# Routing weights multiplied into silu on GpSimd, ahead of VectorE's gate product

**Profiler page.** How to read it: one execution, slowest core, us unless ns; L and a number is a source line. 1 busy time by engine, 2 the same in 40 slices (tenths; PEclk the granted TensorE clock), 3 DMA queues, 4 the chain that set the end, 5 groups by cost and what they waited for, 6 DMA issues and landing times.

```text
span 284.8 us, 4492 instructions
## 1 busy us (share of the span) xinstructions
PE 280.5 (98%) x1276; PEld 233.8 (82%) x1276; DVE 168.8 (59%) x265; ACT 112.3 (39%) x221; POOL 109.1 (38%) x75
## 2 busy tenths in 40 slices
PE   8999999999999999999999999999999999999995
PEld 8888888888888888888888888888888888888884
DVE  1798655666655456665545566655545666555674
ACT  2868542344444222444432234444322344443340
POOL 2001395443343344433433444334334443343340
PEclk9999999999999999999999999999999999999999
DMA  5731595444333444543333544423434443332203
GB/s 149 247 94 59 164 287 159 129 129 124 92 95 94 110 129 129 129 109 100 88 108 110 129 129 129 115 86 105 99 110 129 129 129 106 98 98 66 74 0 147
DMA packets 17984, 33.55 MB, mean 118 GB/s; under 512 B 2778, under 2 KB 8410, under 8 KB 17980
## 3 DMA queue, kind: packets, MB, share of 16 engines
q1 hardware_dynamic: 17788, 33.24, 41.7%
q0 software_dynamic: 48, 0.13, 0.2%
q10 hardware_dynamic: 144, 0.13, 0.1%
HBM read 32.18 MB, written 1.31 MB: 118 GB/s over the span
## 4 chain that ended last, share of the span: by engine, by line
PE 96%; DMA 2%; DVE 1%; issue 0%; POOLq 0%; DVEq 0%
PE gate_ps L682 11%; PE gate_ps L681 11%; PE gate_ps L680 11%; PE up_ps L682 10%; PE up_ps L680 10%; PE up_ps L681 10%; PE acc L682 10%; PE acc L681 10%; PE acc L680 10%; PE acc L694 1%; DMA gathered<-in_cond_w,table_row 1%; DMA itok_sb<-in_itok 1%; PE acc L714 0%; PE acc L787 0%; PE acc L786 0%
## 5 line engine op out<-in xcount | busy, mean ns | idle before, releaser
L329 POOL TENSOR_TENSOR inter<-inter,route_bc 128x512 f32<-128x512 f32 x64 | 104.1, 1630 | 162.6 <-DVE inter L533 134.9
L539 DVE TENSOR_TENSOR inter_lo<-inter,inter_hi 128x512 fp32r<-128x512 f32 x64 | 75.1, 1177 | 0.2
L371 ACT ACTIVATE dp_hi<-dp_raw 128x256 fp32r<-128x256 f32 x32 | 13.2, 417 | 150.6 <-PE acc L682 150.6
L524 DVE TENSOR_TENSOR dp_lo<-dp_raw,dp_hi 128x256 fp32r<-128x256 f32 x32 | 14.3, 448 | 92.0 <-ACT dp_hi L371 92.0
L680 PE MATMUL gate_ps<-h_hi,gu_hi 128*128 128x512 f32 x128 | 49.9, 390 | 0.0
L680 PE MATMUL up_ps<-h_hi,gu_hi 128*128 128x512 f32 x128 | 49.9, 390 | 0.0
L533 DVE TENSOR_TENSOR inter<-silu_sb,up_ps 128x512 f32<-128x512 f32 x64 | 44.0, 687 | 9.9 <-ACT silu_sb L378 5.4
L682 PE MATMUL gate_ps<-h_hi,gu_lo 128*128 128x512 f32 x128 | 49.8, 389 | 0.0
L681 PE MATMUL gate_ps<-h_lo,gu_hi 128*128 128x512 f32 x128 | 49.8, 389 | 0.0
L682 PE MATMUL up_ps<-h_hi,gu_lo 128*128 128x512 f32 x128 | 49.8, 389 | 0.0
L681 PE MATMUL up_ps<-h_lo,gu_hi 128*128 128x512 f32 x128 | 49.8, 389 | 0.0
(11 more groups left out here) (100 smaller groups left out, 205.4 us busy)
## 6 DMA issues: line engine op xcount, KB each, us to landing
route_bc<-routing_dram SPq DMA_DIRECT2D x60, 256.0 KB, 3.9
gu_raw<-in_gu_w SPq DMA_DIRECT2D x32, 256.0 KB, 3.9
dp_raw<-in_dp_w SPq DMA_DIRECT2D x32, 128.0 KB, 2.0
xt_sb<-in_x_t SPq DMA_DIRECT2D x2, 512.0 KB, 5.5
route_bc<-routing_dram SPq DMA_DIRECT2D x8, 128.0 KB, 2.9
out_t<-out_sb SPq DMA_DIRECT2D x3, 256.0 KB, 2.0
x_sb<-in_x SPq DMA_DIRECT2D x2, 256.0 KB, 3.8
x_sb<-in_x SPq DMA_DIRECT2D x1, 512.0 KB, 4.2
```

The costliest lines, as they stand in the source:

```text
L329: pool.tensor_tensor(inter[:, j, :], inter[:, j, :], route_bc[:, s, half * HALF:(half + 1) * HALF], ALU.mult).then_inc(weighted, 1)
L371: act.activation(dp_hi[:, s, :], dp_raw[:, s, :], ACT.Copy).then_inc(dp_hi_ready, 1)
L524: dve.tensor_tensor(dp_lo[:, s, :], dp_raw[:, s, :], dp_hi[:, s, :].bitcast(f32), ALU.subtract).then_inc(dp_ready, 1)
L539: dve.tensor_tensor(inter_lo[:, j, :], inter[:, j, :], inter_hi[:, j, :].bitcast(f32), ALU.subtract).then_inc(inter_ready, 1)
```

**Starting point.**

| what | value |
|---|---|
| median time | 286.68 us (3 runs) |
| profiled execution: time, span | 286.66 us, 284.8 us |
| TensorE busy | 280.5 us (98%), granted clock 1.00 |
| VectorE, ScalarE, GpSimd busy | 168.8, 112.3, 109.1 us |
| chain that ended last | TensorE 96%, DMA 2%, VectorE 1% |
| waits of TensorE over 0.1 us | 1.1 us and 0.2 us, both before the iterations |
| GpSimd product with the routing weights | 64 of 128x512, 1630 ns each |

**Computes.**

```python
h = einsum('bct,bcd->bdt', x, weights[itok])      # 1024 tokens of width 256
logits = h @ gate_w.T                             # 64 experts
topv, topi = top_k(logits, 8); rw = softmax(topv)
W = zeros((N, 64)).at[arange(N)[:, None], topi].set(rw)
gate, up = split(einsum('nh,eih->nei', h, gu_w))  # 64 wide each
inter_w = silu(gate) * up * W[:, :, None]
out = einsum('nei,ehi->nh', inter_w, dp_w)
out += sigmoid(h @ sh_gate1_w.T) * ((silu(h @ sh_gate_w.T) * (h @ sh_up_w.T)) @ sh_down_w.T)
return x + out
```

**Modification.** From iteration index 2 (the third) GpSimd multiplies silu_sb by the routing weights in place, and waits for silu where it waited for the gate product. VectorE's gate product waits for GpSimd, and its result goes straight to ScalarE's high copy. Iterations 0 and 1 keep the old order. The two multiplies of the shared expert move on GpSimd from behind iteration 0 to the second last iteration, behind slots 1 and 3.

```diff
--- before.py
+++ after.py
@@ -318,6 +318,16 @@
                 bounds_check=STATES * QUARTERS - 1, oob_is_err=False).then_inc(gather_in, 16)
             pool.memset(issued[:, :], 0.0).then_inc(gather_issued, 1)
 
+            def weight_silu(i, j):
+
+                s, half = j // 2, j % 2
+                pool.wait_ge(silu_done, i * 4 + (j + 1))
+                if half == 0:
+                    pool.wait_ge(route_in[s], i * 32)
+                pool.tensor_tensor(silu_sb[:, half, :], silu_sb[:, half, :],
+                                   route_bc[:, s, half * HALF:(half + 1) * HALF], ALU.mult
+                                   ).then_inc(weighted, 1)
+
             def weight(i, j, first):
 
                 s, half = j // 2, j % 2
@@ -332,15 +342,22 @@
 
             for j in range(SLOTS):
                 weight(0, j, True)
+            for j in range(SLOTS):
+                weight(1, j, False)
+            with pool.Fori(2, PAIRS // 2 - 2) as i:
+                for j in range(SLOTS):
+                    weight_silu(i, j)
             pool.wait_ge(sh_route_in, 16)
-            for half in range(2):
-                pool.wait_ge(sh_gated, half + 1)
-                pool.tensor_tensor(sh_inter[:, half, :], sh_inter[:, half, :],
-                                   sh_route_bc[:, half * HALF:(half + 1) * HALF], ALU.mult
-                                   ).then_inc(sh_weighted, 1)
-            with pool.Fori(1, PAIRS // 2) as i:
-                for j in range(SLOTS):
-                    weight(i, j, False)
+            for j in range(SLOTS):
+                weight_silu(PAIRS // 2 - 2, j)
+                if j % 2 == 1:
+                    half = j // 2
+                    pool.wait_ge(sh_gated, half + 1)
+                    pool.tensor_tensor(sh_inter[:, half, :], sh_inter[:, half, :],
+                                       sh_route_bc[:, half * HALF:(half + 1) * HALF], ALU.mult
+                                       ).then_inc(sh_weighted, 1)
+            for j in range(SLOTS):
+                weight_silu(PAIRS // 2 - 1, j)
 
 
         @block.scalar
@@ -380,6 +397,7 @@
             def inter_split(i, j, first):
 
                 act.wait_ge(weighted, i * 4 + (j + 1))
+                act.wait_ge(gated, i * 4 + (j + 1))
                 if not first:
                     act.wait_ge(down_done, i * 4 + (j - 3))
                 act.activation(inter_hi[:, j % SLOTS, :], inter[:, j % SLOTS, :], ACT.Copy
@@ -524,9 +542,12 @@
                 dve.tensor_tensor(dp_lo[:, s, :], dp_raw[:, s, :], dp_hi[:, s, :].bitcast(f32), ALU.subtract
                                   ).then_inc(dp_ready, 1)
 
-            def gate(i, j, first):
-
-                dve.wait_ge(silu_done, i * 4 + (j + 1))
+            def gate(i, j, first, weighted_silu=False):
+
+                if weighted_silu:
+                    dve.wait_ge(weighted, i * 4 + (j + 1))
+                else:
+                    dve.wait_ge(silu_done, i * 4 + (j + 1))
                 dve.wait_ge(up_done, i * 4 + (j + 1))
                 if not first:
                     dve.wait_ge(inter_ready, i * 4 + (j - 3))
@@ -629,9 +650,9 @@
             shared_gate(1)
             shared_split_dp()
 
-            def slot(i, j, end=False):
-
-                gate(i, j, False)
+            def slot(i, j, weighted_silu=True, end=False):
+
+                gate(i, j, False, weighted_silu)
                 if j == 0:
                     split_gu(i, 1)
                 if j == 2 and not end:
@@ -645,7 +666,7 @@
 
             inter_split(0, 0)
             for j in range(SLOTS):
-                slot(1, j)
+                slot(1, j, False)
             with dve.Fori(2, PAIRS // 2 - 1) as i:
                 for j in range(SLOTS):
                     slot(i, j)
```

**After the run.** New time over old: 1.080, so slower.

The changed kernel takes 309.54 us (median of 4 runs, 308.79 to 310.46) against 286.81 us for the kernel before in the same comparison: 1.080 times as long, 95% interval 1.078 to 1.082, or 22.7 us more. The profiled execution has a span of 307.2 us, 22.4 us longer than before, at a granted clock of 1.00 as before.

A forecast was written before the change was run, and what follows sets the result against it. TensorE was taken to bound the kernel, with a two-slot period of 8.16 us. A late, held weight split would cost 27 x 1.29 = 34.8 us over 286.7 us, giving 321.5 us, between 304 and 327 us.

The forecast's parts named there:

- TensorE bounds the kernel and nothing can be gained there: All changed iterations: TensorE 98% busy, 96% of the chain of waits; shortening another engine's chain gains nothing; faster 2%.
- The chain silu, product, gate product, split outgrows the 1.35 us: Even slots: GpSimd's product delays VectorE's gate product and the weight split behind it to near 158.9, 0.35 us too late.
- A VectorE subtract between SBUF tiles begun while GpSimd runs is held until GpSimd ends: VectorE's weight split beside the odd slot's GpSimd product: ends 0.55 us after it, at 159.75; PSUM-reading gate product seems not held.
- The loss of 1.29 us a pair: Each pair of slots: TensorE resumes at 159.82 instead of 158.53, and nothing of the delay is absorbed.
- 27 pairs with this loss: Weight splits from iteration 2 on, 13 x 2 + 1, each losing 1.29 us: 34.8 us.
- The shared multiplies change nothing: Shared expert's two multiplies, moved on GpSimd: claimed no effect, since TensorE has no wait there.
- the shorter end chain changes nothing: Chain at the kernel's end, shortened by the change: claimed no effect, since TensorE has no wait there.
- Without the holding, about 296 us: Case that only the holding of the weight split fails to appear: 27 x 0.35 us of loss, about 296 us.

**Why the time came out as it did, and what of the prediction held.**

The main cause: GpSimd's product was put between silu and VectorE's gate product, and in VectorE's fixed order the split of the next gate/up weights stands behind that gate product. It started so late that it ran beside GpSimd's next product, was held by it (1.32 us instead of 0.68 us), and TensorE, which is never idle in these iterations before, had to wait for the weights in 26 pairs of slots. Each pair grew from 8.15 to 8.97 us; 26 x 0.82 = 21.3 us of the 22.7 us. About 1 us more is lost in the last iteration. Both halves of the cause were isolated, in kernels measured beside the kernel before at 286.45 us. With the odd slot's product made to wait until the split was done, the kernel took 292.88 us: the late start alone costs 0.20 us a pair. With GpSimd's products left where they were but written to a tile that nothing reads (this kernel leaves the routing weights out of these iterations), and the gate product not waiting for them, each split was still held (1.25 us), now by the product of its own slot, and the kernel took 286.87 us, as fast as before: the hold alone costs nothing. With the product in front of the gate product and the split still held (1.38 us), but the split put ahead of the gate product, it took 287.99 us.

- TensorE bounds the kernel and nothing can be gained there: right. Neither the changed kernel nor any of the four variants measured was faster than the kernel before.
- The chain silu, product, gate product, split outgrows the 1.35 us by which the split used to be early, and the loss repeats in each pair: right. TensorE's waits name gu_lo, the low half of the weights, 26 times.
- A VectorE subtract between SBUF tiles begun while GpSimd runs is held until GpSimd ends, a gate product that reads PSUM is not: right. The split ended 0.55 us after GpSimd, and a gate product begun 0.24 us after a GpSimd product, in the kernel with the split put ahead, still took 0.68 us. The Trainium skill (SBUF — State Buffer, section "Who interferes with whom") says that a VectorE instruction with two SBUF inputs contends with a GpSimd one that reads SBUF, and one with at most one SBUF input, outside the 2-port modes, does not; the trace agrees with both, 1.32 us for the split and 0.69 us for the gate product.
- The loss of 1.29 us a pair: the mis-sized term. It measured 0.82 us. The sum let the even slot's product run from 155.86 to 157.53, the odd one's on to 159.20, the split end 0.55 us later and TensorE resume at 159.82, where 158.53 was due. I took 1.67 us for GpSimd's product from a row in which GpSimd had itself been held, for it began at 156.67 beside a VectorE subtract that ran from 156.50 to 157.18. With VectorE out of the way the same product takes 1.29 us, which the kernel before shows too, in the fastest of its 64 (1282 ns). Put through the same sum, the even product ends at 155.86 + 1.29 = 157.15, the odd one starts behind its silu at 157.38 and ends at 158.67, the split at 159.22, TensorE resumes at 159.29 instead of 158.53: 0.76 us. That is near the measured 0.82 us, but not its parts: the wait itself was about 0.68 us, and 0.14 us is a slower run of matmuls behind it, which the sum did not have.
- 27 pairs with this loss: 26 waited. In the last one a shared copy on ScalarE delays the odd slot's product, the split takes 0.68 us, and TensorE does not wait.
- The shared multiplies change nothing: right (286.74 us with them moved alone). That the shorter end chain changes nothing: wrong by about 1 us. In the last iteration TensorE waits 0.7 us for a low half of inter, in the changed kernel and in both variants that keep the product in front of the gate product (292.88 and 287.99 us). It is absent where the product is not in front of it or only the shared multiplies are moved. The subtract that writes this half stands behind a gate product as well: in the changed kernel it starts at 293.94, behind a gate product that waited for GpSimd, and takes 1.17 us beside GpSimd's next product; before, the same subtract took 0.68 us and nobody waited for it. That its place in the order is the reason here too was not tested by itself.
- Without the holding, about 296 us (0.35 us a pair): it was 292.88 us, with 0.20 us a pair and about 1 us at the end. The product's length is not the whole of this miss: with 1.29 us for it, the same sum has the split done at about 158.5, just in time, and no loss. The sum is thus short by 0.20 us here. In one pair of that kernel silu came 0.88 us after the weight load that opens the odd slot (165.22 to 166.10), where it came 0.75 us after it before (154.45 to 155.20), and the matmuls behind a late weight load ran slower.

The 321.5 us forecast was thus 12 us too high (34.8 us of loss against 22.7), mainly through one duration read from a row that already contained a hold. With 1.29 us in its place the sum gives 27 x 0.76 = 20.5 us of loss, 2 us too little: the slower matmuls and the last iteration are not in it.

**What to carry to other kernels.**

On an engine with a fixed order, what a new wait delays is everything queued behind it; look for the instruction there with the least spare time, here a weight split that has nothing to do with the product that was moved. Take a duration from executions that ran undisturbed: the minimum of a group beside its median (1282 and 1668 ns here) shows that the typical one contains a wait. When such work must be moved, put the independent, urgent instruction ahead of the one that waits: that order alone gave back 21.2 of 22.7 us.

**What the runs showed of the hardware that was not expected.**

The hold works both ways, and costs less than waiting out the other. Views of the single line of GpSimd's product, before and after (ns min/median/max):

```profile
L329 POOL TENSOR_TENSOR inter<-inter,route_bc x64: 1282/1668/1744, 27.3 to 273.3; 128x512 f32<-128x512 f32 x64
```

```profile
L327 POOL TENSOR_TENSOR silu_sb<-silu_sb,route_bc x56: 1287/1292/1728, 50.1 to 293.3; 128x512 f32<-128x512 f32 x56
```

Most products before contain some 0.4 us of hold behind a VectorE subtract; in the changed kernel the median has none. A held GpSimd product from 156.67 to 158.34 ended 1.16 us after the subtract at 157.18, against 1.29 us undisturbed; a held VectorE subtract ended 0.55 us after GpSimd, against 0.68 us. So 0.13 us of the held instruction is not added. Either that much of it is done before the hold bites, or the holder lets go before its recorded end; the runs do not tell these apart. The Trainium skill (SBUF — State Buffer, section "SBUF: two separate sides") calls it an exclusive lock that the first to start keeps for its whole instruction; the order of ends agrees in each pair shown (the first to start ended at 157.18, 169.40 and 285.87, the other at 158.34, 169.95 and 287.03).

TensorE pays for a wait beyond the gap itself. In the changed kernel a slot that began behind a wait took 165.40 - 161.18 = 4.22 us from first matmul to the next slot's first, where an undisturbed one takes 4.08 us. Of the 0.82 us of a pair, 0.14 us is this slower run, at the same granted clock of 1.00. It goes with a late weight load and not with the gap: in the last such pair the matmul came on time at 286.10, but its weight load started only 0.10 us ahead of it (286.00) instead of 0.22 us, and that slot took 290.23 - 286.10 = 4.13 us. Why the matmuls then follow each other a little more slowly was not tested.
